# Attention scores in two-bank pairs with one exponential each, and row maxima taken over half the keys at a time

## The diff under test

Each PSUM slot of the scores now holds two heads (two banks), and there are two of them; one exponential reads both. The heads go in the order 0, 1, 2, 3. Each row slot is one bank of 512 keys, and there are three; each maximum is two reductions into `part_max`, joined by an elementwise minimum of the negated maxima once per unit. The value projection's output goes through two row slots instead of one. In the first batch the maxima catch up at up to 4 a step where it was 3.

```diff
-SCORE_RING, ROW_RING = 3, 2
+SCORE_RING, ROW_RING = 2, 3
+PAIR = 2
...
-HEAD_ORDER = (0, 2, 1, 3)
-LAST_HEAD = HEAD_ORDER[-1]
+HEAD_PAIRS = ((0, 1), (2, 3))
+LAST_PAIR = HEAD_PAIRS[-1]
+KEY_HALVES = TOK // HALF
...
-    return [(n // (2 * TILES), n % (2 * TILES) // GH, n % GH ^ 1) for n in range(first, last)]
+    return [(n // (2 * TILES), n % (2 * TILES) // GH, n % GH + hh, kh)
+            for n in range(first, last, PAIR) for kh in range(KEY_HALVES) for hh in (1, 0)]
...
     due = 2 * (n + LEAD)
-    return min(due, 2 * OPENING_LEAD + 3 * n) if catching_up else due
+    return min(due, 2 * OPENING_LEAD + 4 * n) if catching_up else due
...
+        part_max = sb("part_max", [P, 2, KEY_HALVES, GH, HT], F32)
...
-        row_bank = [ctx.enter_context(nc.psum_tensor(f"row_bank{i}", [P, TOK], F32)) for i in range(ROW_RING)]
-        score_bank = [ctx.enter_context(nc.psum_tensor(f"score_bank{i}", [P, HALF], F32)) for i in range(SCORE_RING)]
+        row_bank = [ctx.enter_context(nc.psum_tensor(f"row_bank{i}", [P, HALF], F32)) for i in range(ROW_RING)]
+        score_pair = [ctx.enter_context(nc.psum_tensor(f"score_pair{i}", [P, PAIR, HALF], F32)) for i in range(SCORE_RING)]
+        score_bank = [pair[:, 0, :] for pair in score_pair]
         pv_bank = ctx.enter_context(nc.psum_tensor("pv_bank", [P, HALF], F32))
...
-                    return score_bank[n % SCORE_RING]
+                    return score_bank[n % SCORE_RING] if key[0] != "exp" else score_pair[n % SCORE_RING]
...
-                def scores(u, c, hh):
-
-                    r, pair = head_rows(hh)
+                def scores(u, c, heads):
+
                     qh, g = divmod(u, GROUPS)
-                    bank = score_slot(("exp", (u, c), hh))
-                    rows = slice(r, r + KS)
-                    nc.tensor.matmul(bank[:], k_op[rows, 2 * g + pair, c * P:(c + 1) * P],
-                                     q_op[rows, 2 * g + pair, qh * HALF:(qh + 1) * HALF],
-                                     start=True, stop=True).then_inc(S["score_filled"], 1)
+                    bank = score_slot(("exp", (u, c), heads))
+                    for n, hh in enumerate(heads):
+                        r, pair = head_rows(hh)
+                        rows = slice(r, r + KS)
+                        mm = nc.tensor.matmul(bank[:, n, :], k_op[rows, 2 * g + pair, c * P:(c + 1) * P],
+                                              q_op[rows, 2 * g + pair, qh * HALF:(qh + 1) * HALF],
+                                              start=True, stop=True)
+                    mm.then_inc(S["score_filled"], 1)
...
-                        unit, t, hh = tile
+                        unit, t, hh, kh = tile
                         r, pair = head_rows(hh)
                         qh, g = divmod(unit % UNITS, GROUPS)
-                        if t == 0 and hh == 1:
+                        if t == 0 and hh == 1 and kh == 0:
 
                             wait(pe, group_loaded[g], seg.after(f"loaded{g}", ("load_kb", g)) if unit >= UNITS
                                  or unit < 2 else seg.after(f"loaded{g}", ("load_kb", g - GROUPS)))
                         bank = row_slot(("max", tile))
                         q0 = qh * HALF + t * P
-                        for kh in range(2):
-                            mm = nc.tensor.matmul(half_of(bank, kh), q_op[r:r + KB, 2 * g + pair, q0:q0 + P],
-                                                  half_of(k_op[r:r + KB, 2 * g + pair], kh), start=True, stop=True)
-                            if kh:
-                                mm.then_inc(S["row_filled"], 1)
-                            yield
+                        nc.tensor.matmul(bank[:], q_op[r:r + KB, 2 * g + pair, q0:q0 + P],
+                                         half_of(k_op[r:r + KB, 2 * g + pair], kh), start=True,
+                                         stop=True).then_inc(S["row_filled"], 1)
+                        yield
 
                 def values(u, c):
...
-                    wait(pe, S["score_read"], seg.after("score", ("exp", (u, c), LAST_HEAD)))
+                    wait(pe, S["score_read"], seg.after("score", ("exp", (u, c), LAST_PAIR)))
...
-                        for hh in HEAD_ORDER:
-                            if hh == LAST_HEAD and not step.maxima and step.pv:
+                        for heads in HEAD_PAIRS:
+                            if heads == LAST_PAIR and not step.maxima and step.pv:
                                 values(*step.pv)
-                            scores(u, c, hh)
+                            scores(u, c, heads)
+                            next(rows, None)
                             next(rows, None)
                     for _ in rows:
...
                         wait(act, S["pv_done"], seg.after("pv", divmod(TILES * u + c - 2, TILES)))
-                        for hh in HEAD_ORDER:
-                            bank = filled(("exp", (u, c), hh))
-                            nc.scalar.activation(probs[:, c % 2, hh, :], bank[:], ACT.Exp).then_inc(S["score_read"], 1)
+                        for heads in HEAD_PAIRS:
+                            bank = filled(("exp", (u, c), heads))
+                            nc.scalar.activation(probs[:, c % 2, heads[0]:heads[0] + PAIR, :], bank[:],
+                                                 ACT.Exp).then_inc(S["score_read"], 1)
                     if step.finished is not None:
...
-                        tile = ("max", (i, HT - 1, GH - 2))
+                        tile = ("max", (i, HT - 1, GH - 2, KEY_HALVES - 1))
                         dve.wait_ge(S["row_read"], seg.after("row", tile))
                         nm, r = neg_max[:, buf], max_rest
+                        then(nc.vector.tensor_tensor(nm, part_max[:, buf, 0], part_max[:, buf, 1], ALU.min))
...
-                        unit, t, hh = tile
+                        unit, t, hh, kh = tile
                         bank = filled(("max", tile))
-                        nc.vector.tensor_reduce(neg_max[:, unit % 2, hh, t:t + 1], bank[:], AX_X, ALU.max,
+                        nc.vector.tensor_reduce(part_max[:, unit % 2, kh, hh, t:t + 1], bank[:], AX_X, ALU.max,
                                                 negate=True).then_inc(S["row_read"], 1)
```

## The computation

```python
# x: (4, 1024, 128); 16 heads of width 8
q, k, v = split(x @ Wq.T + bq), split(x @ Wk.T + bk), split(x @ Wv.T + bv)
cross_kv = cross(k @ Wks.T + bks, v @ Wvs.T + bvs)
scores = (q @ k^T + (q @ Wqs.T + bqs) @ cross_kv^T) * temp       # 1024 x 1024 per head
out = softmax(scores) @ v
x = layernorm(x + merge(out) @ Wo.T + bo)
x = layernorm(x + relu(x @ W1 + b1) @ W2 + b2)
```

## Baseline

| what | us |
|---|---|
| time, median of 3 runs (lowest, highest) | 889.17 (888.23, 891.55) |
| span of the profiled execution | 885.0 |
| TensorE busy | 797.9 (90%) |
| VectorE busy | 700.5 (79%) |
| ScalarE busy | 604.8 (68%) |
| VectorE busy from 51 to 820 us (769 us, "the middle") | 169.1 + 166.6 + 163.4 + 149.6 = 648.7 |
| VectorE idle ahead of the second FFN product's bank | 42.2 |
| chain that ended last | PE 61%, DVE 19%, ACT 11%, issue 7% |

### One profiled run, no edit

One profiled execution on the slowest core, in us unless ns is written; L12 is line 12 of the kernel. 1 busy time (PEld: TensorE's weight loads), 2 busy tenths in 40 slices (PEclk: granted clock), 3 DMA queues, 4 the chain that ended last, 5 costly groups with the idle time before them and its releaser, 6 DMA issues.

```text
span 885.0 us, 15216 instructions
## 1 busy us (share of the span) xinstructions
PE 797.9 (90%) x4925; PEld 243.8 (28%) x4925; DVE 700.5 (79%) x904; ACT 604.8 (68%) x1173; POOL 146.8 (17%) x163
## 2 busy tenths in 40 slices
PE   7488898999999999999989999999999999999976
PEld 3022222322323223322323223232232223222323
DVE  7689888888798777898878876898889887988212
ACT  3027778678687776778767766777877787878761
POOL 3000204020020404210020502402020200210021
PEclk9579999999999999999999999999999999999999
DMA  3740000082230000054211000017222000000000
GB/s 116 179 111 2 2 2 2 13 176 49 39 86 4 2 2 1 26 111 113 39 53 39 1 2 3 26 31 157 39 50 51 2 2 2 26 3 2 2 24 13
DMA packets 26127, 35.43 MB, mean 40 GB/s; under 512 B 5376, under 2 KB 14336, under 8 KB 26048
## 3 DMA queue, kind: packets, MB, share of 16 engines
q1 hardware_dynamic: 26048, 34.42, 17.2%
HBM read 18.94 MB, written 15.47 MB: 39 GB/s over the span
## 4 chain that ended last, share of the span: by engine, by line
PE 61%; DVE 19%; ACT 11%; issue 7%; DMA 0%; SPq 0%; DVEq 0%; POOL 0%; POOLq 0%; ACTq 0%
PE pv_bank L433 23%; PE score_bank L402 16%; DVE neg_max L747 13%; ACT probs L622 7%; PE row_bank L419 5%; PE score_bank L521 3%; PE row_bank L529 3%; PE score_bank L452 2%; ACT hid L612 2%; PE row_bank L492 1%; PE row_bank L508 1%; PE row_bank L456 1%; DVE stats L658 1%; PE pv_bank L497 1%; PE score_bank L463 1%
## 5 line engine op out<-in xcount | busy, mean ns | idle before, releaser
L747 DVE TENSOR_REDUCE neg_max<-row_bank 128x1 f32<-128x1024 f32 x512 | 600.7, 1217 | 90.2 <-PE row_bank L419 86.5
L622 ACT ACTIVATE probs<-score_bank 128x512 f32<-128x512 f32 x1024 | 529.9, 603 | 137.0 <-PE score_bank L402 135.4
L419 PE MATMUL row_bank<-k_op,q_op 51*128 51x512 bf16 x1024 | 340.4, 393 | 32.4 <-DVE neg_max L747 12.6
L402 PE MATMUL score_bank<-q_op,k_op 54*128 54x512 bf16 x1024 | 326.4, 383 | 40.9 <-ACT probs L622 15.5
L433 PE MATMUL pv_bank<-probs,v_cur 128*32 128x512 f32 x2048 | 273.6, 606 | 0.7 <-ACT probs L622 0.7
L402 PEld LDWEIGHTS score_bank<-q_op,k_op 54*128 54x128 bf16 x1024 | 79.0, 93 | 313.9 <-ACT probs L622 178.2
L419 PEld LDWEIGHTS row_bank<-k_op,q_op 51*128 51x128 bf16 x1024 | 76.0, 94 | 113.1 <-DVE neg_max L747 69.5
L784 POOL TENSOR_SCALAR rstd<-mean_var 128x4 f32<-128x4 f32 x16 | 3.7, 234 | 354.9 <-DVE mean_var L666 251.9
L433 PEld LDWEIGHTS pv_bank<-probs,v_cur 128*32 128x32 f32 x2048 | 40.3, 108 | 65.9 <-issue 49.1
L602 ACT ACTIVATE max_row<-score_bank 48x128 bf16<-48x128 bf16 x32 | 8.7, 271 | 46.8 <-PE score_bank L485 46.8
L734 DVE TENSOR_TENSOR pre_ln<-row_bank,x_b 128x256 f32<-128x256 f32 x16 | 6.8, 424 | 42.2 <-PE row_bank L529 42.2
(11 more groups left out here) (96 smaller groups left out, 381.0 us busy)
## 6 DMA issues: line engine op xcount, KB each, us to landing
q_op<-stacked_q SPq DMA_DIRECT2D x32, 192.0 KB
k_op<-stacked_k SPq DMA_DIRECT2D x32, 192.0 KB
stacked_q<-q_parts SPq DMA_DIRECT2D x16, 192.0 KB, 3.1
stacked_k<-k_parts SPq DMA_DIRECT2D x16, 192.0 KB, 3.0
xT<-x_t SPq DMA_DIRECT2D x4, 512.0 KB, 3.9
stacked_q<-q_parts SPq DMA_DIRECT2D x16, 128.0 KB, 3.1
stacked_k<-k_parts SPq DMA_DIRECT2D x16, 128.0 KB, 3.1
resid_in<-x SPq DMA_DIRECT2D x8, 256.0 KB, 2.9
```

The source lines that it names most:

```text
L402: nc.tensor.matmul(bank[:], k_op[rows, 2 * g + pair, c * P:(c + 1) * P], q_op[rows, 2 * g + pair, qh * HALF:(qh + 1) * HALF], start=True, ...
L419: mm = nc.tensor.matmul(half_of(bank, kh), q_op[r:r + KB, 2 * g + pair, q0:q0 + P], half_of(k_op[r:r + KB, 2 * g + pair], kh), start=True, ...
L622: nc.scalar.activation(probs[:, c % 2, hh, :], bank[:], ACT.Exp).then_inc(S["score_read"], 1)
L747: nc.vector.tensor_reduce(neg_max[:, unit % 2, hh, t:t + 1], bank[:], AX_X, ALU.max, negate=True).then_inc(S["row_read"], 1)
```

## Timing with the edit

The edit cost 8.2% of the run time.

The kernel after takes 961.0 us (959.6 to 967.7), against 889.6 us for the kernel before in the same runs: ratio 1.082, 95% interval 1.078 to 1.085. The loss is 71 us. The profiled executions span 959.3 and 885.0 us.

What follows compares the result with a forecast made beforehand. Three engines nearly tie in plain steps; with the loop through ScalarE opened, VectorE was to set the middle: 710 busy + 70 idle = 780 us against 769, plus a few us in the opening, +13: 902 us, range 876 to 926.

Steps and rivals of the forecast that it cites:

- VectorE's added work: Each maximum becomes two reductions: +60 us of vector time over 256 steps, with some 9 us of minimums and smaller additions.
- VectorE's idle time in the middle of the run: Of 120 us idle in the 769 us middle, about 70 stay, giving 710 + 70 = 780 us.
- the smaller ring: Three half-width row banks hold only 1.95 us of VectorE's work, against 2.35, so it still starves in long side jobs.
- The few us set down for the start: In the opening, where reductions run alone, a few us more were forecast.
- 649 + 60 + 9 us: VectorE's middle: 649 us before, +60 for halved reductions, some 9 for minimums; forecast as about 710 us.
- The old loop: Fourth score matmul waits for the first exponential, then values follow: 2.4 to 2.5 us a step; two pairs open it.
- The merged exponential: On ScalarE, one exponential over 1,024 saves a fixed cost: near 0.95 us, so 1.9 us a step.
- The halved reduction: A 512-wide reduction takes about 0.69 us, 0.65 back to back; four make 2.6 us a step against 2.35.

## Looking back

### Why the direction was right and the size was wrong

The forecast was a slower kernel by about 13 us, 902 us with a range of 876 to 926; measured were 961.0 us, 71 us above before. The direction came out right by luck: it was forecast for VectorE's added work, and halving the maxima in the kernel before, with four row banks, cost only 3.7 us. The loss has another cause, which the forecast had no term for.

**The main cause.** The ring of row banks holds three quarters of what a step puts into it. The fourth maximum matmul of a step waits until VectorE has reduced the step's first half, and the value matmuls, 1.0 us of TensorE, stand behind it in program order. TensorE waited 79.5 us for the reduction in the profile, where it waited 12.6 us before. With the fourth maximum matmul moved behind the values, and nothing else changed, the kernel took 912.5 us: 48.5 of the 71 us. With the maxima halved in the kernel before and single score banks kept, three row banks gave 937.6 us and four gave 893.9 us: 43.6 us for one bank.

**The step that failed** is the one on VectorE's idle time in the middle of the run: "I expect about 70 of its 120 us of idle time to stay: 710 + 70 = 780 us for the middle against 769". The prediction did see the smaller ring, but weighed it only as a store of work for VectorE (1.95 us against 2.35 us). It never asked at which instruction TensorE waits when the ring is full, and what stands behind it. VectorE's idle time did not shrink, it grew, from 184.5 to 220.1 us over the span. From 51 to 890 us it was busy for 683.5 us and idle for 155.5, where 710 and 70 were forecast for the middle. (Its terms, 649 + 60 + 9 us, add up to 718 and not 710; that changes nothing here.) The sum built on a VectorE nearer to its limit had no term for a new loop of 2.71 us against 2.4 us. The few us set down for the start were too few as well: by the end of the third of 32 units 16.8 us were lost.

**The old loop was opened, but that bought nothing.** It was said that two pairs free the loop through the first exponential, at 2.4 to 2.5 us a step. They do: in a plain step ScalarE waits 0.83 us for scores, 0.33 us before, and no score matmul waits for an exponential. The new loop closed on the same value matmuls at a longer period, so the slack went to ScalarE's idle time.

**The merged exponential** was sized well (0.95 us; 1,024 elements took 496.6/512 = 0.97 us back to back), and no gain from it shows here: with two exponentials for one, the kernel after took 962.3 us.

**The halved reduction** was sized too high and given the wrong role. It was put at 0.65 us back to back and +60 us in all. Four take 2.48 us (0.62 each), and the group rose from 600.7 to 634.4 us, +34; VectorE as a whole +39. A reduction by itself took 0.684 us, near the 0.69 forecast. The Trainium skill, page "VectorE: DVE Perf Modes", section "The TRN2 errata", charges an operation from PSUM to SBUF 120 cycles plus one an element; an estimate from it, at the page's 0.96 GHz, is 658 ns for 512 and 1,192 ns for 1,024 elements. The trace agrees within 4%, with 684 and 1,217 ns. Back to back, two halves cost only 2 x 0.62 - 1.175 = 0.065 us more than a whole. With four banks nearly all of it hides: VectorE works 31 us more than before, and the kernel was 3.7 us slower. With three banks it is less hidden once the wait for a bank is out of the way: with the fourth maximum matmul moved behind the values, VectorE's share of the chain that ended last rose from 24% to 36%, and the kernel stayed 22.3 us above before.

**The order of the pair was overlooked.** The change puts two score matmuls ahead of the first maximum matmul, where before there was one, on the other half of the array, which it overlapped. That is 0.2 us more in the loop. With one maximum matmul behind each single score matmul, in the kernel after, the time was 925.3 us: 35.8 us back. This and the 48.5 us are two ways to relieve the same loop; both at once were not tried.

Taken in this order, the medians split the loss like this, against 890.2 us:

| what is added | time, us | step, us |
|---|---|---|
| halved maxima, four row banks | 893.9 | +3.7 |
| one row bank fewer | 937.6 | +43.6 |
| pairs, merged exponential, maxima still one by one | 925.3 | -12.3 |
| maxima two by two behind a pair | 961.0 | +35.8 |

The third row also changes the order of heads and halves, so its 12 us are those of the pairs only if that order costs nothing, which wasn't tried.

### What to carry to other kernels

Count the slots of a PSUM ring against what TensorE puts into it in one round of the loop, and look at what stands behind the first matmul that must wait. Here a ring one slot short of a round made the reduction's 0.69 us part of the loop, though VectorE was idle for 220 us. If the banks must be given away, move the matmul that waits behind the long independent work, and feed the consumer that closes the loop first.

### What was not expected of the hardware

With three row banks TensorE stays at its lower clock for longer at the start of the first batch. The stretch from 51 to 120 us, the row of before and then that of after. Behind the stretch and its length stand the busy us of PE, PEld, DVE, ACT and POOL (with instructions), then the granted clock as a share of 2.4 GHz, the DMA share and GB/s:

```profile
51.00:120.00 69.00, 62.24 (x352) 15.26 (x350) 58.93 (x61) 44.39 (x87) 6.35 (x4) 0.96 0.08 19
```

```profile
51.00:120.00 69.00, 60.06 (x276) 13.30 (x276) 50.04 (x91) 32.48 (x38) 6.36 (x4) 0.79 0.09 20
```

In after the clock was at 1.2 GHz from 70 to 80 us (0.50), where before had 2.4 GHz from 60 to 120 us (1.00). In its timeline, a step at the lower clock and the values at the higher:

```profile
75.09 1.94 PE L438 MATMUL pv_bank<-probs,v_cur 128*32 128x512 f32 x8
...
79.31 1.93 PE L438 MATMUL pv_bank<-probs,v_cur 128*32 128x512 f32 x8
...
83.33 1.06 PE L438 MATMUL pv_bank<-probs,v_cur 128*32 128x512 f32 x8
```

The values take 1.9 us there and a step 79.31 - 75.09 = 4.22 us, against 2.71 us later. The third unit's result leaves `pv_bank` at 154.63 us in after and at 137.88 us before, so of the 74.3 us between the two profiled spans 16.8 are lost in the first three of 32 units. The same mark is at 148.86 us with the values moved ahead, at 149.99 us with three row banks and single score banks, at 145.82 us with the maxima one by one, and at 138.36 us with four row banks. Over 51 to 120 us the mean clock was 0.82, 0.81, 0.89 and 0.95 in these. The kernels with single score banks and three or four row banks differ in that bank alone: 0.81 against 0.95. So the longer low clock comes with the short ring. What TensorE does there: while VectorE catches up on the maxima, it waits a reduction for each matmul (in after six of them took 3.56 us from 67.38 us on, 0.59 us each, about the pace of the reductions). That these waits keep the clock down is likely but not shown, and how much of the 16.8 us is the clock's and how much the waits' was not separated.
